# Row sums of a head's exps: transposes and a VectorE reduction against products with a column of ones

**Profiler page.** One profiled execution on the slowest core, in us unless ns is written; L12 is line 12 of the kernel. 1 busy time (PEld: TensorE's weight loads), 2 busy tenths in 40 slices (PEclk: granted clock), 3 DMA queues, 4 the chain that ended last, 5 costly groups with the idle time before them and its releaser, 6 DMA issues.

```text
span 2910.1 us, 60485 instructions
## 1 busy us (share of the span) xinstructions
PE 2707.1 (93%) x20528; PEld 2495.1 (86%) x20528; DVE 2076.5 (71%) x4140; ACT 1956.8 (67%) x4168; POOL 1654.4 (57%) x1678
## 2 busy tenths in 40 slices
PE   6889999999889999999889999999988999999996
PEld 4688989898569999999757999999976899999995
DVE  3478787878447878787844877777865587878785
ACT  3477676767457777676745877777756577777674
POOL 3279898966215656565711656656552275656563
PEclk8899999999999999999999999999989999999998
DMA  5446565622421212121231122212133121212112
GB/s 170 151 145 218 179 207 181 212 72 73 149 64 38 102 45 102 44 102 45 102 130 47 56 77 66 81 59 88 58 135 95 43 88 44 101 46 92 55 55 102
DMA packets 97919, 285.10 MB, mean 98 GB/s; under 512 B 9936, under 2 KB 18256, under 8 KB 94416
## 3 DMA queue, kind: packets, MB, share of 16 engines
q1 hardware_dynamic: 97616, 281.24, 28.3%
HBM read 237.16 MB, written 44.04 MB: 97 GB/s over the span
## 4 chain that ended last, share of the span: by engine, by line
PE 59%; ACT 5%; issue 5%; DVE 4%; POOL 3%; DMA 1%; DVEq 0%; ACTq 0%; POOLq 0%; SPq 0%
PE bank L1061 34%; PE dn L1061 12%; PE sp L1061 9%; ACT ph L739 2%; POOL kept_s L534 2%; PE bank L1127 1%; ACT sp L744 1%; PE sp L1229 1%; DVE sua L960 1%; PE sp L1308 1%; DVE mcol L941 1%; POOL orw L553 1%; ACT kept_s L721 0%; POOL ol L557 0%; PE sp L1221 0%
## 5 line engine op out<-in xcount | busy, mean ns | idle before, releaser
L534 POOL TENSOR_TENSOR kept_s<-kept_s,mrow 128x512 f32<-128x512 f32 (+1 forms) x896 | 1065.4, 1219 | 574.7 <-ACT mrow L729 574.5
L952 DVE TENSOR_TENSOR pl<-sp,ph 128x512 fp32r<-128x512 f32 (+1 forms) x896 | 576.5, 643 | 61.0 <-ACT sp L744 59.3
L739 ACT ACTIVATE ph<-kept_s 128x512 fp32r<-128x512 f32 (+1 forms) x896 | 534.1, 596 | 46.9 <-POOL kept_s L534 42.2
L744 ACT ACTIVATE sp<-kept_s 128x512 f32<-128x512 f32 (+1 forms) x896 | 506.1, 565 | 4.2 <-DVE sua L960 4.2
L1061 PE MATMUL dn<-ph,vh 128*128 128x256 f32 (+1 forms) x1664 | 491.3, 295 | 2.2 <-DVE pl L952 1.8
L1061 PE MATMUL dn<-ph,vl 128*128 128x256 f32 (+1 forms) x1664 | 472.9, 284 | 0.0
L1061 PE MATMUL dn<-pl,vh 128*128 128x256 f32 (+1 forms) x1664 | 472.4, 284 | 0.0
L960 DVE TENSOR_TENSOR sua<-sp,sua 128x512 f32<-128x512 f32 (+1 forms) x640 | 399.8, 625 | 0.0
L721 ACT ACTIVATE kept_s<-bank 128x512 f32<-128x512 f32 x384 | 228.5, 595 | 225.5 <-PE bank L1061 223.8
L721 ACT ACTIVATE kept_s<-sp 128x512 f32<-128x512 f32 x384 | 228.6, 595 | 182.9 <-PE sp L1061 178.7
L1061 PEld LDWEIGHTS dn<-ph,vh 128*128 128x128 f32 (+1 forms) x1664 | 318.7, 192 | 10.2 <-DVE pl L952 3.4
(11 more groups left out here) (145 smaller groups left out, 6658.3 us busy)
## 6 DMA issues: line engine op xcount, KB each, us to landing
wqx<-wq SPq DMA_DIRECT2D x128, 512.0 KB, 3.4
wox<-wo SPq DMA_DIRECT2D x64, 1024.0 KB, 4.9
wk<-wk SPq DMA_DIRECT2D x32, 512.0 KB, 3.3
wvx<-wv SPq DMA_DIRECT2D x16, 1024.0 KB, 6.6
raw<-in_ctx_t SPq DMA_DIRECT2D x48, 200.0 KB, 2.5
wqk<-in_ws SPq DMA_DIRECT2D x17, 513.0 KB, 4.0
raw<-in_wq_in SPq DMA_DIRECT2D x32, 256.0 KB, 4.0
wq<-hib SPq DMA_DIRECT2D x32, 256.0 KB, 2.0
```

What stands on the lines that cost most here:

```text
L534: nc.gpsimd.tensor_tensor(kept_s[:, n % 2, i:z, :], kept_s[:, n % 2, i:z, :], mrow[:, n % 2, :].unsqueeze(1).broadcast_to([P, z - i, S]), ...
L739: nc.scalar.activation(ph[:, k % PH, 0:cols], src, ACT.Exp, scale=XSCALE).then_inc(ph_ok, 1)
L744: nc.scalar.activation(pbank[k % 2][:, 0:cols], src, ACT.Exp, scale=XSCALE).then_inc(pr_ok, 1)
L952: nc.vector.tensor_tensor(pl[:, k % PH, 0:cols], src, ph[:, k % PH, 0:cols], ALU.subtract).then_inc(pl_ok, 1)
```

**Timings so far.**

| | before |
|---|---|
| time, median of 3 (range), us | 2927.25 (2918.7 to 2929.63) |
| the profiled execution: own time / span, us | 2911.91 / 2910.1 |
| busy over the span: PE, PEld, DVE, ACT, POOL | 93%, 86%, 71%, 67%, 57% |
| busy in 950 to 1450 us (cross-attention), us of 500: PE, PEld, DVE, ACT, POOL | 485.18, 467.69, 398.28, 366.60, 310.55 |
| granted TensorE clock, 950 to 1450 us | 0.99 |
| chain that ended last, by engine | PE 59%, ACT 5%, issue 5%, DVE 4%, POOL 3% |
| VectorE waited for the product before its reciprocal (L967) | 94.3 us, 69 times |
| TensorE matmuls waited for VectorE's maxima (L941) | 24.2 us, 60 times |

**Computes.**

```python
def _L0_xattn_ref(query, kv, Wq, bq, Wkv, bkv, Wo, bo):   # HID 512, NHEAD 32, NKV 8, HDIM 128, G 4
    B, L, _ = query.shape
    Lk = kv.shape[1]
    scale = jnp.asarray(1.0 / np.sqrt(HDIM), query.dtype)
    q = (query @ Wq + bq).reshape(B, L, NKV, G, HDIM)
    k_, v_ = jnp.split(kv @ Wkv + bkv, 2, axis=-1)
    k = k_.reshape(B, Lk, NKV, HDIM)
    v = v_.reshape(B, Lk, NKV, HDIM)
    scores = jnp.einsum('blkgd,bmkd->bkglm', q, k) * scale
    attn = jax.nn.softmax(scores, axis=-1)
    o = jnp.einsum('bkglm,bmkd->blkgd', attn, v).reshape(B, L, NHEAD * HDIM)
    return o @ Wo + bo
```

**Modification.** For each of the 128 heads, the two fp32 products of `suc` with a column of ones, which give a 128 x 2 result, become two 128 x 128 transposes of `suc` into the first half of `mbank`. VectorE then sums each transposed block over its columns (one reduction, 128 x 2 from 128 x 256), waits for its own result through a new semaphore, and takes the reciprocal of that. What GpSimd does before and what TensorE does after is unchanged.

```diff
+        rsum = sb("rsum", [P, TB])
...
-        sz_ok, sf_ok = (sem(n) for n in ("sz_ok", "sf_ok"))
+        sz_ok, sf_ok, sx_ok = (sem(n) for n in ("sz_ok", "sf_ok", "sx_ok"))
...
                     n = b * NHB + h
                     dve.wait_ge(sx_mm, n + 1)
                     dve.wait_ge(rd_mm, n)
-                    nc.vector.reciprocal(rs[:, :], mbank[:, 0:TB]).then_inc(rs_ok, 1)
+                    nc.vector.tensor_reduce(rsum[:, :], mbank[:, 0:S].rearrange("p (a n) -> p a n", a=TB), AX.X, ALU.add).then_inc(sx_ok, 1)
+                    dve.wait_ge(sx_ok, n + 1)
+                    nc.vector.reciprocal(rs[:, :], rsum[:, :]).then_inc(rs_ok, 1)
...
                     pe.wait_ge(sf_ok, n + 1)
                     pe.wait_ge(mr_ok, n + (2 if h + 1 < NHB else 1))
                     for tb in range(TB):
-                        last = mm(mbank[:, tb:tb + 1], suc[:, tb * P:(tb + 1) * P], cst[:, C_ONE:C_ONE + 1], True, True)
+                        last = nc.tensor.transpose(mbank[:, tb * P:(tb + 1) * P], suc[:, tb * P:(tb + 1) * P], ident)
                     last.then_inc(sx_mm, 1)
```

**Effect.** The kernel now needs 0.89% more time.

The changed kernel took 2945.43 us (median; 2936.44 to 2950.14), the kernel before on the same chips 2920.16 us: ratio 1.0089, 95% interval 1.0071 to 1.0106, so it is slower by 25 us. (Further down, a difference in us beside a ratio is the ratio times the kernel before.) The profiled execution took 2936.98 us, its span is 2935.2 us against 2910.1.

A forecast was written before the change was run, and what follows sets the result against it. The prediction took TensorE to bound the cross-attention (busy 485 of 500 us). Minus 28 us for the transposes, plus 28 for waits on nearly every head, plus some 12 of other delays gave 12 us more, 2939 us, range 2911 to 2966.

The forecast's parts named there:

- TensorE's part: Per cross-attention head, the second matmul behind starts after 0.34 us instead of 0.56: 0.22 us less, 28 us over 128 heads.
- the handover chain: From transposes to finished reciprocal in each head: result at about 1.04 us, TensorE comes at 0.82, waits 0.2 or more.
- the sum of the waits: TensorE's added waits for the reciprocal, entered in the total as 0.22 us on nearly every head, 28 us.
- the 22 us: Heads where TensorE already waited for the reciprocal, 49 of 128: 0.45 us lost in each, at most 22 us together.
- The chances: Odds given for the whole kernel: faster by over 0.5% 0.14, within 0.5% 0.44, slower by over 0.5% 0.42.
- The term for VectorE's other delays: VectorE's 58 us of new work delays some maxima and low halves: up to 15 us allowed, some 12 for other delays summed.
- The strongest way to the other side: Waits at the reciprocal only replace later TensorE waits, 28 us stay won: 2899 us; faster by over 0.5% had 0.14.

**Why the prediction was right in its direction and short in its size.**

The main cause of the 25 us: VectorE's reduction stands between the sum and the reciprocal, on which TensorE waits. With the transposes alone the kernel takes 2889.7 us (27 us less than before); with a reduction that nobody waits for 2904.8 us; with the reduction ahead of the reciprocal, which is the change, 2945.4 us. Taken in ratios, that is 0.93% won by the transposes, 0.48% lost to VectorE's added work, and 1.34% (39 us) lost because the reciprocal comes later. The three terms add up to the measured 0.89% by construction; each has an uncertainty of some 0.2 to 0.25%. The traces show the third in its place: between the first transpose and the first matmul that spreads the reciprocals it takes, summed over the 128 heads, 166.2 us with the reduction behind the reciprocal and 204.2 us with it ahead, 38 us more.

- That transposes shorten TensorE's part by 0.22 us per head was right: the second matmul behind starts at 0.34 us where it was 0.56 to 0.57. That this is 28 us in all, and the kernel with transposes alone 27 us faster, is in part luck. Where VectorE comes late, TensorE only waits longer: between the first product or transpose and the spreading, the 60 late heads win 0.05 us each and the 68 others 0.21 us, 17 us in all. The other 10 us come with a higher granted clock of TensorE (0.974 on average before, 0.981 to 0.982 with the transposes alone). The difference of some 0.0075 over 2900 us is up to 22 us of lost time, an estimate; that it makes the 10 us is not shown. The clock does not explain the 25 us, as that of the changed kernel (0.973 to 0.978) is not lower than before. The Trainium skill, "TensorE: Matmul & The Clock Gate", Part 4, gives about 275 ns for a 128 x 128 bf16 transpose inside a kernel; the rows of this trace show a median of 272 ns for one in fp32, and 0.38 us for a pair. The same section says that transposes don't count toward TensorE's clock as matmuls do; from 950 to 1450 us, in the cross-attention, the granted clock was 0.99 before and 1.00 after, so two more transposes per head among matmuls cost no clock here.
- That the handover chain (transposes 0.38 us, reduction 0.41, reciprocal 0.17, 0.04 between them) would bring the reciprocal at 1.04 us was right to the hundredth, and so was a stop of TensorE of 0.2 us or a little more in the heads in which VectorE was waiting (its load of the reciprocals stands idle 0.27 us, median). These heads end even: 1.156 us before, 1.098 after.
- The step that failed is the sum of the waits. It counted 0.22 us on nearly every head (28 us), which only takes back what the transposes win, and left out of the total the heads in which VectorE comes late, though the text had priced them at 0.45 us each and up to 22 us together. Measured head by head against the kernel before, between the first product or transpose and the spreading, 60 heads lose 0.38 us each (23 us), most of them 0.45 us, and the 68 others win 0.06 us (4 us): 19 us where the sum had nothing. Against the kernel with transposes alone, the reduction costs the 60 heads 0.43 us each and the 68 others 0.16 us, 36 us in all where 28 stood. With the 22 us the forecast would have been 34 us over the kernel before, instead of 12; 25 were measured. The chances leaned the same way: the change within 0.5% had 0.44, and slower by over 0.5%, which came, 0.42.
- The term for VectorE's other delays, some 12 us, was of the right order: the reduction costs 8 us behind the reciprocal with products and 14 us with transposes, though a part of the 14 goes with the clock (0.979 against 0.981 to 0.982). In the profiled executions 6 us of the 25 lie outside the handovers.
- The strongest way to the other side, 2899 us, in which the new waits only replace waits that TensorE would have had a little later, did not happen. It does act in part: when the spreading was moved behind the projections, 48.6 us of wait vanished at the reciprocals and 34.6 us appeared elsewhere. But the stop in its early place costs time that no later wait gives back.
- VectorE's added work as the whole cause is refuted by two pairs of kernels: ahead of the reciprocal against behind it is 1.32% against 0.29% with products, and 0.89% against minus 0.45% with transposes. What the pairs don't part is the idle time of the handover: with the reduction ahead VectorE also gives 0.13 us more per head, since the reciprocal waits for its result. That is 16 us of VectorE's time; 41 us of it (0.32 us per head) cost 8 to 14 us behind the reciprocal, so by that rate it would be 3 to 6 of the 39 us, an estimate.

**What to carry to other kernels.**

A cross-engine round trip (TensorE to VectorE and back) has a spare time, the distance between the result and the moment at which the first engine comes for it; compute it for the two kinds of passes apart, those in which the second engine is waiting and those in which it comes late, as the late ones pay every added nanosecond in full. Which heads are late is set by the schedule and can be read from the trace of the kernel before. Moving work from a saturated engine to one with 20% idle loses if it lands in such a round trip: here 0.22 us won per head cost 0.16 us in one half of the heads and 0.43 us in the other, plus the load. Before such a move, time the same instruction ahead of the handed-over result and behind it; the difference (38 us against 8 here) tells which of the two counts.

**What the runs showed of the hardware.**

- A dependent VectorE instruction pays for its wait: behind the reduction the reciprocal starts 0.458 us after it (median of 128), while behind the maxima's reduction of the same shape an instruction that doesn't need its result starts after 0.33 us. The Trainium skill, "VectorE: DVE Perf Modes", "The DRAIN you can't avoid", says that a result read by the next instruction of the same engine can be read stale, which a semaphore or an instruction between them removes, and that in a chain of eight copies a semaphore after each cost nothing extra; the first isn't tried here, and on the second the measurement differs, with 0.13 us more behind this reduction.
- An fp32 product with a single column is not cheap: the four matmuls of the two products take 0.09 us each (0.36 us from the first to the matmul behind them), so a product takes 0.18 us, and matmuls with 256 columns in fp32r start 0.12 us apart.
- A reduction of 128 x 256 to 128 x 2 took 0.424 us from PSUM and 0.399 us from SBUF.
- TensorE's clock fell right behind a stop. In the last three sequences of the kernel before, nine of the 18 stops of 1.0 to 1.1 us for the reciprocals are followed within 1 us by 3.4 us at half clock (1.2 GHz), and there is no other such stretch between the first spreading of a sequence and its last. Where one follows the third head of eight, the way to the next head's products takes 15.1 us instead of 13.6. The kernel with transposes alone stops 1.1 us in the same 18 heads and has no such stretch behind any of them; why is open.
